# Two convolution blocks: float32 products on sixteen 32x32 parts of TensorE instead of three float16 products of split operands

**Profiler page.** How to read it: one execution, slowest core, us unless ns; L and a number is a source line. 1 busy time by engine, 2 the same in 40 slices (tenths; PEclk the granted TensorE clock), 3 DMA queues, 4 the chain that set the end, 5 groups by cost and what they waited for, 6 DMA issues and landing times.

```text
span 213.1 us, 7992 instructions
## 1 busy us (share of the span) xinstructions
PE 204.3 (96%) x3322; PEld 122.7 (58%) x3325; DVE 143.9 (68%) x292; ACT 143.8 (67%) x182; POOL 110.1 (52%) x348
## 2 busy tenths in 40 slices
PE   7999898999999999999999999999999999999990
PEld 2344546556567557755675576556765777555550
DVE  3668789899579967995799669965673476242200
ACT  2106330697499879874888889598958896699522
POOL 5513470405677767666768673878646803630000
PEclk9999999999999999999999999999999999999998
DMA  6899991000995079528940625052605172336336
GB/s 232 287 329 416 408 411 74 0 3 3 256 383 168 3 197 353 159 98 251 349 113 3 200 84 118 5 179 80 146 0 166 37 195 104 102 103 195 107 105 192
DMA packets 12373, 35.23 MB, mean 165 GB/s; under 512 B 2288, under 2 KB 2544, under 8 KB 12336
## 3 DMA queue, kind: packets, MB, share of 16 engines
q1 hardware_dynamic: 12336, 34.71, 49.5%
HBM read 17.93 MB, written 16.78 MB: 163 GB/s over the span
## 4 chain that ended last, share of the span: by engine, by line
PE 87%; SPq 4%; DMA 3%; DVE 2%; issue 2%; ACTq 0%; DVEq 0%; ACT 0%
PE acc L871 79%; PE acc L815 4%; DMA x<-x 3%; PE psg L802 2%; DVE bn L553 2%; SPq L496 1%; SPq L479 1%; PE psg L804 1%; SPq L505 1%; ACTq L312 0%; SPq L506 0%; DVE hl L609 0%; SPq L497 0%; SPq L504 0%; SPq L508 0%
## 5 line engine op out<-in xcount | busy, mean ns | idle before, releaser
L871 PE MATMUL acc<-lo,w_hi 64*64 64x512 f16 x768 | 84.3, 380 | 0.0
L871 PE MATMUL acc<-hi,w_hi 64*64 64x512 f16 x768 | 83.9, 380 | 0.0
L871 PE MATMUL acc<-hi,w_lo 64*64 64x512 f16 x768 | 83.8, 380 | 0.0
L710 ACT ACTIVATE stage<-acc,out_bias,unscale 128x512 f32<-128x512 f32 x64 | 47.9, 773 | 19.0 <-PE acc L871 18.6
L626 DVE SCALAR_TENSOR_TENSOR lo<-x,rstd,hi 128x1040 f16<-128x1040 f32 (+3 forms) x36 | 41.9, 1177 | 14.7 <-ACT hi L701 14.6
L871 PE MATMUL acc<-hl,w_hi 64*64 64x374 f16 (+1 forms) x576 | 44.9, 328 | 1.9 <-DVE hl L609 1.0
L553 DVE BATCH_NORM_STATS2 bn<-x 128x6 f32<-128x374 f32 (+6 forms) x88 | 43.9, 547 | 3.7 <-DMA x<-x 3.6
L871 PEld LDWEIGHTS acc<-lo,w_hi 64*64 64x64 f16 x768 | 35.6, 107 | 17.2
L871 PEld LDWEIGHTS acc<-hi,w_lo 64*64 64x64 f16 x768 | 35.7, 107 | 16.5
L871 PEld LDWEIGHTS acc<-hi,w_hi 64*64 64x64 f16 x768 | 35.6, 107 | 16.6 <-issue 0.4
L701 ACT ACTIVATE hi<-x,rstd 128x1040 f16<-128x1040 f32 (+3 forms) x36 | 38.5, 1078 | 2.7 <-POOL rstd L427 1.3
(11 more groups left out here) (108 smaller groups left out, 171.4 us busy)
## 6 DMA issues: line engine op xcount, KB each, us to landing
out<-stage SPq DMA_DIRECT2D x39, 256.0 KB, 3.4
x<-x SPq DMA_DIRECT2D x8, 715.0 KB, 6.6
x<-x SPq DMA_DIRECT2D x8, 552.5 KB, 8.4
x<-x SPq DMA_DIRECT2D x8, 455.0 KB, 7.5
out<-stage SPq DMA_DIRECT2D x7, 512.0 KB, 2.7
x<-x SPq DMA_DIRECT2D x8, 390.0 KB, 4.0
out<-stage SPq DMA_DIRECT2D x22, 128.0 KB, 2.6
w_base<-w SPq DMA_DIRECT2D x1, 256.0 KB, 2.7
```

What stands on the lines that cost most here:

```text
L710: nc.scalar.activation(stage[:, k // 2, 512 * (k % 2):512 * (k % 2) + 512], acc[:, bank, :], ACT.Identity, bias=out_bias[n % 2][:, 0:1], s ...
L871: mm = nc.tensor.matmul(acc[H * j:H * j + H, turn.bank, 0:rows * cols].rearrange("p (y x) -> p y x", x=cols), w[lanes, col:col + H], rhs[l ...
```

**Old kernel.**

- time, median of 3: 214.97 us (214.26 to 217.55)
- profiled execution: 214.85 us, span 213.1 us, granted TensorE clock 0.997
- PE busy: 204.3 us (96%), 3322 instructions
- DVE, ACT, POOL busy: 143.9 us (68%), 143.8 us (67%), 110.1 us (52%)
- share of the chain that ended last: PE 87%, SPq 4%, DMA 3%, DVE 2%
- low half of block 1 on DVE (L626): 36 instructions, 41.9 us
- high half on ACT (L701), mean subtracted on ACT (L693): 36 instructions each, 38.5 and 38.2 us
- eviction on ACT (L710): 64 instructions, 773 ns each

**Reference program.**

```python
# block 0: the convolution is done by FFT; only the upper left part of the
# image (34x34 cells of 2x2 pixels) gets a nonzero result
x = x + _L0_conv_ref(_gn(x), L0_conv_weight, L0_conv_bias, 1, 1)
# block 1: a plain 3x3 convolution, padding 1
x = x + _L1_conv_ref(_gn(x), L1_conv_weight, L1_conv_bias)

def _gn(v, G=16, eps=1e-5):
    g = v.reshape(B_, G, C_ // G, H_, W_)
    m = jnp.mean(g, axis=(2, 3, 4), keepdims=True)
    s = jnp.var(g, axis=(2, 3, 4), keepdims=True)
    return ((g - m) / jnp.sqrt(s + eps)).reshape(v.shape)
```

**Modification.** All products become float32 with operands of float32, on 32x32 parts of the array: nine products for a chunk instead of three times six quarters, in four sets that work at once. The splitting, the scaling of weights and the guard are gone. DVE normalises block 0 in one instruction into its own buffer. Block 1 is normalised in place, on DVE for the first image and on ACT for the others. All eight images have buffers of their own. For the first image the deviations are worked out on DVE except for the power. The order of work comes from latest starts instead of a table of leads. Results of a chunk lie in rotated groups of 32 lanes, and the stores put them back in up to four transfers.

```diff
-TAPS = (4, 2)
-SHIFTS = (1, 1, 0, 1, 1, 1, 0, 0)
-COLUMN, ROUND, REST, DRAIN, HOP = 5 / 12, 5.7, 400.0, 300.0, 100.0
+SETS = 4
+TAPS = (4, 2, 2, 1)
+EARLY = 1
+FRONT = 1
+SHIFTS = (1, 1, 2, 2, 3, 3, 1, 2)
+SHIFTS_LAST = (1, 1, 2, 2, 3, 3, 0, 0)
+COLUMN, ROUND, REST, DRAIN, HOP = 20 / 12, 5.0, 400.0, 300.0, 100.0
...
-                turn_steps = steps_of(delta)
-                hl, tap = turn_steps[k]
+                across_y, across_x = delta // 2, delta % 2
...
-                for j in range(2):
+                for j in range(4):
                     c = j ^ job.shift
                     a = c ^ delta
-                    lanes = slice(H * a, H * a + H)
-                    dy, dx = (c if delta else tap // 2), tap % 2
-                    col = (2 * dy + dx) * P + H * c
+                    lanes = slice(Q * a, Q * a + Q)
+                    dy = c // 2 if across_y else (k // (1 if across_x else 2))
+                    dx = c % 2 if across_x else k % 2
+                    col = (2 * dy + dx) * P + Q * c
                     if conv:
-                        col = (col + TURN * a) % 512
-                        w = (w1_lo if hl == "hl" else w1_hi)[n % 2]
-                        rhs = (lo1 if hl == "lh" else hi1)[n % 2]
+                        weights = folded_centre[n][lanes, :] if delta == 3 else w[1][lanes, col:col + Q]
+                        rhs = xs[n]
...
-                    mm = nc.tensor.matmul(acc[H * j:H * j + H, turn.bank, 0:rows * cols].rearrange("p (y x) -> p y x", x=cols),
...
+                    mm = nc.tensor.matmul(acc[Q * j:Q * j + Q, turn.bank, 0:rows * cols].rearrange("p (y x) -> p y x", x=cols),
...
+            def normalise0(n, p):
...
+                done(nc.vector.tensor_scalar(to[:, r0:r0 + rows, 0:REG], xs[n][:, SRC + r0:SRC + r0 + rows, SRC:SIDE],
+                                             neg_mean[0][n][:, 0:1], rstd[0][n][:, 0:1], ALU.add, ALU.mult))
...
+            def normalise1(n, p):
...
+                nc.vector.tensor_scalar(area, area, neg_mean[1][n][:, 0:1], rstd[1][n][:, 0:1], ALU.add,
+                                        ALU.mult).then_inc(op1_ready, 1)
...
+            def normalise1(n, p):
...
+                nc.scalar.activation(area, area, ACT.Identity, bias=shifted_mean[n][:, 0:1],
+                                     scale=rstd[1][n][:, 0:1]).then_inc(op1_ready, 1)
...
-                ins = nc.tensor.matmul(psg[:, 2 * kind:2 * kind + 2], group[:], mvs[kind][n % 2][:], start=True, stop=True)
-                if kind:
-                    ins = nc.tensor.matmul(psg[:, 4:5], ones[:], mvs[kind][n % 2][:, 1:2], start=True, stop=True)
-                ins.then_inc(sums[kind], 1)
+                nc.tensor.matmul(psg[:, 2 * kind:2 * kind + 2], group[:], mvs[kind][n][:], start=True,
+                                 stop=True).then_inc(sums[kind], 1)
```

More of the change, by code:

```diff
@@ L39 @@
 CH1 = OUT // L1_ROWS
-FINE = [(0, 9)] + [(9 + 8 * k, 8) for k in range(7)]
+FINE = [(0, 9), (9, 8), (17, 8), (25, 8), (33, 16), (49, 16)]
 COARSE = [(0, 17)] + [(17 + 16 * k, 16) for k in range(3)]
@@ L100, in parts_of @@
     return [(0, 13), (13, 11), (24, 10)] if n == 0 else [(0, REG)]
-def steps_of(delta):
-    return [(hl, tap) for hl in PRODUCTS for tap in range(TAPS[delta])]
 def columns(job):
     return OUT * L1_ROWS if job.conv else REG * L0_ROWS[job.part][1]
-def work_order(images):
[L117 to L129, removed]
-    for c in range(2):
[L131 to L136, removed]
@@ new lines, in tap_time, with latest_starts @@
+def tap_time(job):
+    return columns(job) * COLUMN + ROUND
+def latest_starts(items, operands, due, end):
+    users = {}
+    for name, sources in [*[(name, item[3]) for name, item in items.items()], *operands.items()]:
+        for source in set(sources):
+            users.setdefault(source, []).append(name)
+    missing = {name: len(users.get(name, [])) for name in [*items, *operands]}
+    bound = {name: end for name in missing}
+    bound.update(due)
+    ranked = sorted(due, key=due.get)
+    for (_, n, conv, part), later in zip(ranked, ranked[BANKS - 2:]):
+        bound["evict" if conv else "add", n, part] = due[later]
+    front = {}
+    ready = [name for name in missing if not missing[name]]
+    while ready:
+        name = ready.pop()
+        if name in items:
+            on, time, image, sources = items[name]
+            front[name] = bound[name] - time * STRETCH[min(image, 2)] - 2000.0 * (on == "dma")
+        else:
+            sources = operands[name]
+            front[name] = min(bound[name] - 2000.0, due.get(name, end))
+        for source in set(sources):
+            bound[source] = min(bound[source], front[name] - MARGIN)
+            missing[source] -= 1
+            if not missing[source]:
+                ready.append(source)
+    for name, (_, _, image, _) in items.items():
+        if name[0] == "load":
+            front[name] = min(front["load", name[1], q] for q in range(len(PIECES)) if q >= name[2])
+    return {name: front[name] - 1000.0 * ((0.0, *SOONER)[image] if image < 3 else 0.0)
+            for name, (_, _, image, _) in items.items()}
@@ L137, in work_order, with item, after @@
+def work_order(images):
+    items = {}
+    def item(image, name, on, time, *sources):
+        items[name] = (on, time, image, sources)
+    def after(name, n):
+        return [(*name, n - 1)] if n else []
+    fixed, per = TIME["op"]["dve"]
+    for c in range(2):
+        item(0, ("w", c), "dma", 700)
+    item(0, ("group",), "dma", 200)
+    item(0, ("small",), "dma", 1500)
+    item(0, ("constants",), "pool", TIME["constants"], ("small",))
     for n in range(images):
-        late, early = due0(n), due1(n)
+        on = "dve" if n < EARLY else "pool"
@@ L139, in work_order @@
         last = len(pieces_of(n)) - 1
         for q, (r0, r1) in enumerate(PIECES):
-            before = [("lo1", n - XB, len(pieces_of(n - XB)) - 1)] if n >= XB else []
-            item(("load", n, q), "dma", 78 * (r1 - r0), n + 0.1 * q, *before)
+            item(n, ("load", n, q), "dma", (95 if n == 0 else 80) * (r1 - r0))
         for k, (r0, rows, c0, cols, q) in enumerate(STATS):
-            item(("stat", n, k), "dve", 150 + 1.04 * rows * cols, late - 7 + 0.1 * q, ("load", n, q))
-        item(("src", n), "dve", TIME["src"], late - 5.5, *[("stat", n, k) for k in range(len(STATS))])
@@ L146, in work_order @@
-        on = "dve" if n == 0 else "pool"
+            item(n, ("stat", n, k), "dve", 150 + 1.04 * rows * cols, ("load", n, q))
+        item(n, ("src", n), "dve", TIME["src"], *[("stat", n, k) for k in range(len(STATS))], *after(("src",), n))
         for p, (_, rows) in enumerate(parts_of(n)):
[L148 to L152, removed]
@@ L169, in work_order @@
-        for k in range(N0):
-            item(("add", n, k), "dve", TIME["add2" if n == 0 and SHIFTS_FIRST[k] else "add"], -100, ("job", n, 0, k))
+            item(n, ("op0", n, p), "dve", fixed + per * rows * REG + TIME["edges"], ("means", 0, n), ("rstd", 0, n),
+                 *[("add", n - 2, k) for k in range(N0) if n >= 2])
+        for k in range(N0):
+            item(n, ("add", n, k), "dve", TIME["add"], ("job", n, 0, k))
+            item(n, ("rstat", n, k), "dve", TIME["rstat"][on], ("add", n, k) if n < EARLY else ("clear", n))
@@ new lines, in work_order @@
+        if n >= EARLY:
+            item(n, ("clear", n), "pool", TIME["clear"], *[("add", n, k) for k in range(N0)], *([("clear", n - 1)] if n > EARLY else []))
+        item(n, ("region", n), "dve", TIME["region"], *[("rstat", n, k) for k in range(N0)], *after(("region",), n))
+        item(n, ("pad1", n), "dve", TIME["pad1"], ("means", 1, n), *after(("pad1",), n))
+        item(n, ("fold", n), on, TIME["fold"][on], ("rstd", 1, n), *after(("fold",), n))
+        for p, (r0, rows) in enumerate(pieces_of(n)):
+            by = "dve" if n < FRONT else "act"
+            item(n, ("op1", n, p), by, TIME["op"][by][0] + TIME["op"][by][1] * rows * SIDE, ("pad1", n), ("rstd", 1, n),
+                 *[("op1", n - 1, p) for p in range(len(pieces_of(n - 1))) if n])
@@ L171, in work_order @@
         for k in range(CH1):
-            item(("evict", n, k), "act", TIME["evict"], -100, ("job", n, 1, k))
+            item(n, ("evict", n, k), "act", TIME["evict"], ("job", n, 1, k))
             if k % 2:
[L174 to L177, removed]
+                item(n, ("store", n, k // 2), "dma", 1300, ("evict", n, k - 1), ("evict", n, k))
@@ L185, in work_order @@
[L185 to L189, removed]
+            item(n, ("mom", kind, n), on, TIME["mom"][on][kind], (("src", "region")[kind], n), *([("constants",)] if kind else []),
+                 *after(("mom", kind), n))
+            item(n, ("sums", kind, n), "pe", TIME["sums"], ("mom", kind, n), ("group",))
@@ new lines, in work_order @@
+            reader = "dve" if n < EARLY else "act"
+            item(n, ("copy", kind, n), reader, TIME["copy"][reader], ("sums", kind, n))
```

(202 more changed lines are left out.)

427 lines of the change are left out of this document (119 added, 308 removed).

**Forecast.** The prediction took TensorE to bound the kernel from block 1's first product to its last. Its sum was 215 - 9 + 2 (end) - 1 = about 207 us, range 198 to 222.

**Effect.** Change in run time: +20.3%.

The changed kernel takes 259.39 us (median of 4 runs, 257.86 to 260.22) against 216.18 us before (median of 4): a ratio of 1.203, 95% interval 1.189 to 1.216. It is slower by a fifth.

What follows compares the result with a forecast made beforehand.

Steps and rivals of the forecast that it cites:

- stretch: Time from TensorE's first to last product of block 1, 44.98 to near 206 us before; forecast to stay near 161 us.
- group sums: Sums using the whole array, interrupting TensorE's products in the stretch; forecast 0.8 us lost each, 14 times: 11 us.
- The product work is then equal, about 150 us: Block 1 products on TensorE: 1.93 us a chunk after against 1.97 before, so about 150 us against 153.
- The strongest way to slower: Sixteen 32x32 parts not fully overlapping, or issue costing 10%: stretch 15 us longer, time 222 us.
- Slower: The outcome that the changed kernel loses time, beyond the within-2% case; chance 0.24.
- The front: Time before block 1's first product: 3 us off first start, 4 to 5 off last chain, 2 lost; about 36 instead of 45.
- The end: End of the stretch: four open turns instead of two and more evictions add 2 to 3 us.

**Why the prediction was wrong.**

The forecast was 207 us, with a stretch of 161: 150 us of products, against 153 before, and 11 of group sums. The stretch took 205.3 us, 44 more than forecast, and it began 11.6 us later than forecast.

The main cause: sixteen parts with float32 products don't reach column time (what their columns alone would take), since TensorE doesn't hold enough products at once. Each product is two passes (a pass is one weight load and one matmul), 1.05 us from its first start to its landing, and only about sixteen are in hand, one for each part, so the next product of a part comes late. When every product was done twice, the passes added cost 31.2 ns each over the whole kernel, where column time is 24.8, and 30.6 in the stretch alone, where it is 25.2. For the 5809 passes of the changed kernel's stretch that is 178 to 181 us, 31 to 37 us over column time, and most of the 42 us by which the stretch grew.

The evidence that it is the number in hand: after a group sum 32 weight loads and sixteen first passes start at once, the sixteen second passes follow after 0.45 us, so sixteen parts can run together at nearly column time (0.427 us); but loading goes on only when the first products have landed. With sixteen parts, each chunk's taps in one set, a pass away from the sums took 32.4 ns where column time is 25.3; with twelve parts 35.6 where it is 33.7, so the stretch grew by 10% only (202.6 to 222.8 us); and with eight column time was reached, eight loads every 0.43 us. From the oldest to the newest the trace shows 64 instructions in hand, 32 loads and 32 matmuls. The Trainium skill, Advanced Engine Details and Errata, Engine Queue Depths, gives TensorE a queue of 64, "complicated with tiling"; the traces agree. That the limit is the number of instructions held is the reading that fits these runs best, but it was not varied by itself, and the 6% that twelve parts stay above column time is not explained.

Behind it stands a second limit of nearly the same height: code for 256 instructions takes about 4.05 us to come in (31.6 ns for a pass of two instructions), which showed when the columns were halved and the time fell by 13 us only, to 246.7. By that figure a deeper queue would have won little, an estimate that no run tests.

Point by point, as the prediction put it:

- "The product work is then equal, about 150 us": wrong, and the step that failed: it came out at 178 to 181 us. Four times the cycles on four times the parts is right for the columns (147 us in the stretch); the sum took it that parts are always fed. Before, a product was one pass on one of four parts, and 64 instructions would be eight products for each part (worked out, not run). After, they are one.
- The strongest way to slower, sixteen parts not overlapping fully or issue costing 10%, 222 us: right in kind, too small. The pass came out 21 to 26% above column time. "Slower" had a chance of 0.24.
- Group sums, 0.8 us each: about right. The loads pause for 0.84 us ahead of a sum and go on 0.32 us after it began; 256 instructions with a sum in them take about 4.9 us, without one about 4.1 to 4.2. The forecast counted fourteen of them, 11 us; twelve of the sixteen fall in the stretch, about 10 us.
- The front, 36 us instead of 45: wrong by 11.6 us, it came out at 47.6. First products at 21.59 instead of 19 us. Then the three chunks of the first image, which can use three sets at most at a time, took till 30.6 us, when their first addition began; that their fewer sets are the reason is argued, not tested. The sums of block 1 stand in TensorE's order behind the second image's block 0: DVE had their input ready at 36.0 us, and they ran at 39.2. And TensorE ran out of code while the loads of images filled the DMA engines: four stops, 256 instructions apart, of 1.12, 1.36, 1.03 and 2.90 us, each ending 1.4 to 1.6 us after a packet of code had landed, the last one just ahead of block 1. On the chain that ended last they are 4.5 us (0.62, 0.89, 0.53 and 2.43), where the kernel before had 1.2 us of "issue" on the same part of the chain: the largest piece of the 11.6 that the trace names, and the forecast had no term for it. Behind the last stop the granted clock fell to half for 3.4 us (0.91 on the mean from 40 to 50 us, 0.96 from 50 to 70), 1.2 GHz instead of 2.4.
- The end, 2 to 3 us more: it is 5.6 us from the last product, against 5.2; no part of the loss.
- That DVE and ACT are relieved was right (49 and 65 us less busy) and worth nothing: both were off the path of the stretch before (2% and 0% of the chain that ended last).

What was ruled out: the waits of a chunk's turn for the turn before (without 264 of them the time fell by 4 us only, and the stretch by 2.7); a cost for each instruction whatever its columns (with half of the columns and the stops for code taken out, 23 ns a pass); want of code in the stretch (with each product twice the pace is even over the 256 instructions of a packet, 0.49 to 0.52 us for 32, where with half of the columns the first 32 take 1.26; in the changed kernel stops of over 0.1 us after 256 instructions add up to 2.3 us); weight loads that aren't hidden (with eight parts each part starts a pass every 0.43 us, its column time, and its weights are loaded under the pass before).

What stays open: how the rest of the stretch divides. 178 to 181 us of passes and 10 of sums leave 14 to 17 us, among them the waits (3 us at most), the 3.4 us at half clock at the start, the 2.3 us of stops for code, and perhaps uneven use of the sets, which was not measured. Nor was it tested what code would cost if the queue were no limit.

**What to carry to other kernels.**

When products are split over more and smaller parts of TensorE, count what must be in hand at once, not only columns: parts times passes times two instructions, held for the whole latency of a product (here 1.05 us), against what the engine holds (here 64 instructions, as the loads after a sum show). If that gives one product for each part, the tail of every product shows, and twelve parts do nearly what sixteen do. In the trace, look at the first microsecond after a drain: it shows how many loads go before the engine stops taking more (here 32).

And when a change multiplies the instructions of one engine, work out its pace for 256 of them and compare it with what the trace shows for a packet of code, about 4 us here.

**What the hardware showed that was not expected.**

- A large float32 product on 32x32 parts is two passes of two cycles per column: second passes start 0.45 us after first ones for 512 columns, and with eight parts loads come every 0.43 us (512 columns at two cycles of 2.4 GHz are 0.427).
- TensorE's code comes in packets of 16 KB, 256 instructions, and the engine stops if it uses them faster than one in about 4.05 us (mean of 3.4 to 5.5); a packet is in use 1.2 to 1.6 us after it has landed. The Trainium skill, Advanced Engine Details and Errata, ISA Cache, has the same 16 KB and 256 instructions for a line; the time is from the run with half of the columns.
- In the front the packets started 3.7 to 3.9 us after the code before them was taken up, with image loads under way, against 1.1 to 1.6 us in two thirds of the cases in the run with half of the columns, when only stores ran, and up to 3.3 us there. That the loads delay them is a guess: no run took the loads away.
